# Up's last columns moved into gate's last tile, and the rest of up's last tile split over two halves of the array

## The edit

Up's last 32 columns (1344 to 1375) are laid behind gate's last 96, so that gate's last tile has 128 columns and its bank holds 32 columns of up in partitions 96 to 127. Up's last tile has 64 columns: for these, two of the four k steps write partitions 0 to 63 of up's bank and the other two write partitions 64 to 127, in turn. ScalarE copies the upper half out of PSUM ahead of silu, and VectorE adds it to the lower half, and multiplies in two parts. The LoRA matmuls of the last tiles are 12 and not 8. In VectorE's program, the scale steps of h's first row tile (h_scale) stand behind pair 5 and no longer behind f2.

```diff
@@ -86,8 +86,13 @@
             return ctx.enter_context(nc.semaphore(name))
 
 
-        wg = [sb(f"wg_{h}", [P, KH * F], F16) for h in ("hi", "lo")]
-        wu = [sb(f"wu_{h}", [P, KH * F], F16) for h in ("hi", "lo")]
+
+        w_gu = [sb(f"w_gu_{h}", [P, 2 * KH * F], F16) for h in ("hi", "lo")]
+        LAST_W = (P, 2 * FL - P)
+        UPPER = LAST_W[1]
+        assert UPPER == P // 2
+        wg = [w[:, 0:KH * (F - FL + LAST_W[0])] for w in w_gu]
+        wu = [w[:, KH * (F - FL + LAST_W[0]):] for w in w_gu]
         wd_both = sb("wd_both", [P, 2, KF, H], F16)
         wd = [wd_both[:, 0], wd_both[:, 1]]
 
...
@@ -289,7 +296,11 @@
         wsum = sb("wsum", [P, NP], F32)
         assert KF % 2 == 1
 
-        def gu_width(t, cnt):
+        def gu_width(rnd, n):
+
+            mat, t, cnt = PIECES[n]
+            if rnd == 0 and t == KF - 1:
+                return LAST_W["gu".index(mat)]
             return min(F, (t + cnt) * P) - t * P
 
 
...
-        def tile_at(t):
-
-            return 0 if t == KF - 1 else KH * FL + t * P * KH
+        def tile_at(c, t):
+
+            return 0 if t == KF - 1 else KH * LAST_W[c] + t * P * KH
 
         def split_dest(h, n):
             mat, t, cnt = PIECES[n]
             if mat == "d":
                 return wd[h][0:P if cnt == 2 else FL, t:t + cnt, :].rearrange("p k n -> p (k n)")
-            w = wg[h] if mat == "g" else wu[h]
-            return w[:, tile_at(t):tile_at(t) + KH * gu_width(t, cnt)]
-
-        def gu_tile(w, m):
-
-
-            M = P if m < KF - 1 else FL
-            return [w[:, tile_at(m) + k * M:tile_at(m) + k * M + P] for k in range(KH)]
+            c = "gu".index(mat)
+            return (wg, wu)[c][h][:, tile_at(c, t):tile_at(c, t) + KH * gu_width(0, n)]
+
+        def gu_tile(c, h, m):
+
+            M = P if m < KF - 1 else LAST_W[c]
+            return [(wg, wu)[c][h][:, tile_at(c, m) + k * M:tile_at(c, m) + (k + 1) * M] for k in range(KH)]
...
@@ -686,7 +696,45 @@
             def tiles(p):
                 return range(2 * p, min(2 * p + 2, KF))
 
+            def last_dense(bank, c, first=False):
+
+
+                to = banks[bank][c][:, 0:CH]
+                if first:
+                    pe.wait_ge(s_free, piece_for("gu"[c], KF - 1))
+                w_hi, w_lo = [gu_tile(c, h, KF - 1) for h in range(2)]
+                if c == 0:
+                    for k in range(KH):
+                        split_products(to, w_hi[k], w_lo[k], x_hi[:, k, :], x_lo[:, k, :], k == 0, False)
+                    return
+                for k in range(KH // 2):
+                    for n, (w, xs) in enumerate(((w_hi, x_hi), (w_hi, x_lo), (w_lo, x_hi))):
+                        for j in range(2):
+                            at = k + j * KH // 2
+                            pe.matmul(to[j * UPPER:(j + 1) * UPPER], w[at], xs[:, at, :], start=(k == 0 and n == 0),
+                                      stop=(j == 1 and k == KH // 2 - 1 and n == 2))
+
+            def last_lora(bank, c):
+                to = banks[bank][c]
+                for g in range(GRP):
+                    own = slice(g * TG, (g + 1) * TG)
+                    t = [tst_gu[:, g // 2, n, g % 2, :] for n in range(G2)]
+                    at = [b_col(n, KF - 1) for n in range(G2)]
+                    if c == 0:
+                        pe.matmul(to[0:FL, own], b_gu[0:LR, g, at[0]:at[0] + FL], t[0],
+                                  start=False, stop=(g == GRP - 1))
+                        mm = pe.matmul(to[FL:P, own], b_gu[0:LR, g, at[1] + UPPER:at[1] + FL], t[1],
+                                       start=False, stop=(g == GRP - 1))
+                    else:
+                        mm = pe.matmul(to[0:UPPER, own], b_gu[0:LR, g, at[1]:at[1] + UPPER], t[1],
+                                       start=False, stop=(g == GRP - 1))
+                return mm
+
             def dense_pair(p, bank, first=False):
+                if p == PAIRS - 1:
+                    for c in range(G2):
+                        last_dense(bank, c, first)
+                    return
                 for m in tiles(p):
                     for c in range(G2):
                         dense_tile(m, c, bank, False, first)
@@ -698,12 +746,19 @@
             def lora_pair(p, bank):
                 for m in tiles(p):
                     for c in range(G2):
-                        mm = lora_tile(m, c, bank, m in (2 * p + 1, KF - 1))
+                        if m == KF - 1:
+                            mm = last_lora(bank, c)
+                        else:
+                            mm = lora_tile(m, c, bank, m == 2 * p + 1)
                 mm.then_inc(s_gu, 1)
 
             def gate_up_pair(p, bank):
                 for m in tiles(p):
                     for c in range(G2):
+                        if m == KF - 1:
+                            last_dense(bank, c)
+                            mm = last_lora(bank, c)
+                            continue
                         dense_tile(m, c, bank, True)
                         mm = lora_tile(m, c, bank, True)
                 mm.then_inc(s_gu, 1)
...
@@ -1051,6 +1106,9 @@
                 act.wait_ge(s_gu, PAIRS * i + p + 1)
                 if not (fresh and p < 2):
                     act.wait_ge(s_alo, PAIRS * i + p - 1)
+                if p == PAIRS - 1:
+
+                    nc.scalar.copy(gact[0:UPPER, p % 2, 1], banks[bank][1][UPPER:P, 0:CH])
                 nc.scalar.activation(gact[0:M, p % 2, 0:n].rearrange("p a n -> p (a n)"),
                                      banks[bank][0][0:M, 0:n * CH], ACT.Silu, scale=gate_unscale).then_inc(s_silu, 1)
 
@@ -1341,8 +1399,17 @@
                 k = PAIRS * i + p + 1
                 dve.wait_ge(s_silu, k)
                 a = gact[0:M, p % 2, 0:n].rearrange("p a n -> p (a n)")
-                v.scalar_tensor_tensor(out=a, in0=banks[bank][1][0:M, 0:n * CH], scalar=gate_unscale * ACT_SCALE,
-                                       in1=a, op0=ALU.mult, op1=ALU.mult).then_inc(s_act, 1)
+                if n == 2:
+                    parts = [(a, banks[bank][1][0:M, 0:n * CH])]
+                else:
+                    half = gact[0:UPPER, p % 2, 1]
+                    v.tensor_tensor(half, banks[bank][1][0:UPPER, 0:CH], half, ALU.add).then_inc(s_usum, 1)
+                    dve.wait_ge(s_usum, i + 1)
+                    parts = [(a[UPPER:FL], banks[bank][0][FL:P, 0:CH]), (a[0:UPPER], half)]
+                for gate, up in parts:
+                    made = v.scalar_tensor_tensor(out=gate, in0=up, scalar=gate_unscale * ACT_SCALE,
+                                                  in1=gate, op0=ALU.mult, op1=ALU.mult)
+                made.then_inc(s_act, 1)
                 dve.wait_ge(s_act, k)
                 v.tensor_copy(act_hi[0:M, 2 * p:2 * p + n].rearrange("p a n -> p (a n)"), a).then_inc(s_ahi, 1)
 
@@ -1484,12 +1551,12 @@
                             a_d_lo(i)
                         if n == 4 and not last:
                             a_gu_lo(i + 1)
+                        if n == PAIRS - 1:
+                            h_scale(TILES * done, FSTEPS * done + NBLK, hbuf[:, 0], 0)
                     else:
                         h_block(FSTEPS * done + n, n, n % 2, bank, hbuf)
                         if n == 1 and not last:
                             b_lo_part(i + 3, 0, B_ALL)
-                        if n == NBLK - 1:
-                            h_scale(TILES * done, FSTEPS * done + NBLK, hbuf[:, 0], 0)
                         if n == NBLK:
                             if fresh:
                                 v.memset(qh_rows[:, :, F:], 0.0)
...
+    gate, up = flip("L0_cond_W_gate"), flip("L0_cond_W_up")
+    last_up = up.shape[1] - -up.shape[1] % P
...
+        "wgT": by_tiles(np.concatenate([gate, up[:, last_up:]], axis=1)), "wuT": by_tiles(up[:, :last_up]),
```

More of the change, by code:

```diff
@@ L155, in adaln_ffn @@
         kept_h, kept_qh_rows, kept_qhT, kept_xres = [], [], [], []
-        for n, (wide, rest, turned_rows) in enumerate(((wg[0], wg[1], b_hi), (wu[0], wu[1], b_lo))):
-            kept_h.append(wide[:, :].bitcast(F32).rearrange("p (s f) -> p s f", s=TILES))
+        for n, turned_rows in enumerate((b_hi, b_lo)):
+            wide, rest = [w[:, n * KH * F:(n + 1) * KH * F] for w in w_gu]
+            kept_h.append(wide.bitcast(F32).rearrange("p (s f) -> p s f", s=TILES))
             kept_qh_rows.append(rest[:, 0:QH].bitcast(BF16).rearrange("p (s f) -> p s f", s=TILES))
@@ L254, in adaln_ffn @@
         s_qh_tail = [sem(f"tail_qh{n}_made") for n in range(TAIL_N)]
+        s_usum = sem("up_halves_added")
         s_act = sem("act_made")
@@ L336, in piece_view, with piece_dram @@
                 return mem[0:P if cnt == 2 else FL, 0:cnt * H]
-            return mem[:, 0:KH * gu_width(t, cnt)]
-        def piece_dram(gT, uT, dT, n):
+            return mem[:, 0:KH * gu_width(rnd, n)]
+        def piece_dram(rnd, gT, uT, dT, n):
             mat, t, cnt = PIECES[n]
@@ L345, in piece_dram @@
```

(24 more changed lines are left out.)

## The program it belongs to

```python
gate = lora_add(einsum('bnh,fh->bnf', x, W_gate), x, A_gate, B_gate)   # H = 512 -> F = 1376
up = lora_add(einsum('bnh,fh->bnf', x, W_up), x, A_up, B_up)           # lora_add: + 0.5 * B[idx] @ (A[idx] @ x)
act = silu(gate) * up
y = lora_add(einsum('bnf,hf->bnh', act, W_down), act, A_down, B_down)

q = lambda v: clip(round(v * s), -128, 127) / s                        # s = 127 / max|v| of the row
g, u = q(y) @ ternary(w_gate).T, q(y) @ ternary(w_up).T
out = x + q(square(relu(g)) * u) @ ternary(w_down).T
```

## Where the time went without the edit

| | |
|---|---|
| time, median of 3 runs | 1052.09 us (1049.12 to 1053.41) |
| profiled execution | 1050.69 us, span 1048.8 us |
| mean granted TensorE clock | 0.995 |
| TensorE (PE) busy | 1021.8 us, 97% |
| VectorE (DVE) busy | 608.4 us, 58% |
| ScalarE (ACT) busy | 367.1 us, 35% |
| GpSimd (POOL) busy | 141.8 us, 14% |
| PE busy from 220 to 930 us | 710.0 of 710.0 us |
| DVE busy from 220 to 930 us | 406.7 of 710.0 us |

### Its profile

How to read it: one execution, slowest core, us unless ns; L and a number is a source line. 1 busy time by engine, 2 the same in 40 slices (tenths; PEclk the granted TensorE clock), 3 DMA queues, 4 the chain that set the end, 5 groups by cost and what they waited for, 6 DMA issues and landing times.

```text
span 1048.8 us, 25491 instructions
## 1 busy us (share of the span) xinstructions
PE 1021.8 (97%) x9899; PEld 711.7 (68%) x9899; DVE 608.4 (58%) x1356; ACT 367.1 (35%) x486; POOL 141.8 (14%) x104
## 2 busy tenths in 40 slices
PE   8799897999999999999999999999999999999997
PEld 7567674757668586775857668586675857768443
DVE  7663556583754827466383754837466383753586
ACT  5515544532414314141332414315142331412274
POOL 1402010111101011010111101011010111101050
PEclk9999999999999999999999999999999999999999
DMA  9969866644543463444545434463344445430233
GB/s 302 333 216 280 236 190 213 152 132 134 150 96 104 128 176 114 97 139 120 138 128 136 145 94 106 128 174 116 94 136 124 140 128 132 147 94 26 70 79 101
DMA packets 139405, 150.81 MB, mean 144 GB/s; under 512 B 72641, under 2 KB 112322, under 8 KB 137442
## 3 DMA queue, kind: packets, MB, share of 16 engines
q1 hardware_dynamic: 126482, 126.27, 44.3%
q10 hardware_dynamic: 12880, 23.96, 6.9%
HBM read 86.31 MB, written 8.39 MB: 90 GB/s over the span
## 4 chain that ended last, share of the span: by engine, by line
PE 83%; DVE 4%; SPq 4%; DMA 3%; ACT 3%; issue 2%; POOL 1%; ACTq 0%; POOLq 0%; DVEq 0%
PE ps_o L633 10%; PE ps_o L634 10%; PE ps_o L635 10%; PE ps_u L871 6%; PE ps_g L633 4%; PE ps_u L634 4%; PE ps_g L634 4%; PE ps_u L633 4%; PE ps_g L635 4%; PE ps_u L635 4%; PE ps_g L716 4%; PE ps_u L718 4%; DMA x_stage<-in_xc 1%; SPq L461 1%; PE ps_g L854 1%
## 5 line engine op out<-in xcount | busy, mean ns | idle before, releaser
L1623 POOL TENSOR_TENSOR act_area<-gact,act_area 128x512 f16<-128x512 f32 x96 | 122.4, 1275 | 846.3 <-DVE act_area L1347 846.3
L1344 DVE SCALAR_TENSOR_TENSOR gact<-ps_u,gact 128x512 f32<-128x512 f32 x64 | 43.8, 685 | 182.0 <-ACT gact L1054 182.0
L633 PE MATMUL ps_g<-x_hi,wg_hi 128*128 128x256 f16 x504 | 138.0, 274 | 0.5 <-DVE gact L1344 0.5
L633 PE MATMUL ps_o<-wd_both,act_area 128*128 128x512 f16 (+1 forms) x352 | 134.6, 382 | 3.9 <-DVE wd_both L1240 2.6
L634 PE MATMUL ps_g<-x_lo,wg_hi 128*128 128x256 f16 x504 | 137.9, 274 | 0.0
L635 PE MATMUL ps_g<-x_hi,wg_lo 128*128 128x256 f16 x504 | 137.9, 274 | 0.0
L633 PE MATMUL ps_u<-x_hi,wu_hi 128*128 128x256 f16 x504 | 137.4, 273 | 0.0
L635 PE MATMUL ps_u<-x_hi,wu_lo 128*128 128x256 f16 x504 | 137.4, 273 | 0.0
L634 PE MATMUL ps_u<-x_lo,wu_hi 128*128 128x256 f16 x504 | 137.4, 273 | 0.0
L635 PE MATMUL ps_o<-wd_both,act_area 128*128 128x512 f16 (+1 forms) x352 | 134.4, 382 | 0.0
L634 PE MATMUL ps_o<-wd_both,act_area 128*128 128x512 f16 (+1 forms) x352 | 134.3, 382 | 0.0
(11 more groups left out here) (243 smaller groups left out, 2115.9 us busy)
## 6 DMA issues: line engine op xcount, KB each, us to landing
b_raw<-in_b_all SPq DMA_DIRECT2D x120, 204.0 KB, 3.8
b_gu<-b_hi SPq DMA_DIRECT2D x30, 688.0 KB, 5.7
qhT_area<-in_a_d_all SPq DMA_DIRECT2D x128, 88.0 KB, 2.1
b_gu<-b_lo SPq DMA_DIRECT2D x15, 688.0 KB, 8.0
x_stage<-in_xc SPq DMA_DIRECT2D x15, 512.0 KB, 3.5
x_stage<-in_a_gu_all SPq DMA_DIRECT2D x112, 64.0 KB, 2.7
xres<-in_x SPq DMA_DIRECT2D x28, 256.0 KB, 2.8
out<-xres SPq DMA_DIRECT2D x28, 256.0 KB, 2.6
```

The lines of the kernel that those rows point to most:

```text
L633: pe.matmul(psum_out, l_hi, r_hi, start=first, stop=False)
L1344: v.scalar_tensor_tensor(out=a, in0=banks[bank][1][0:M, 0:n * CH], scalar=gate_unscale * ACT_SCALE, in1=a, op0=ALU.mult, op1=ALU.mult).the ...
L1623: nc.gpsimd.tensor_tensor(act_lo[0:M, 2 * p:2 * p + n].rearrange("p a n -> p (a n)"), gact[0:M, p % 2, 0:n].rearrange("p a n -> p (a n)"), ...
```

## Expected

TensorE, never idle from 220 to 930 us, was taken as the bound, its saving blocked by VectorE's late hand-over. +4 us over 12 chunks, less 1.5 to 2 from four, was summed to +1 to +2.5: 1053 us, range 1044 to 1058.

## On the chip

New time over old: 1.0135, so slower.

The changed kernel takes 1065.22 us (median of 4 runs, 1063.99 to 1067.55) where the kernel before takes 1052.07 us: 1.0135 times as long, 95% interval 1.0114 to 1.0155. It was forecast at 1053 us, between 1044 and 1058. It is slower.

The account below looks back on a forecast made before the run.

Parts of the forecast that it names:

- The halves overlap in pairs: TensorE, up's last tile: twelve matmuls on alternating column halves overlap in pairs, taking 0.65 to 0.8 us instead of 1.31.
- 0.05 to 0.1 us for gate's extra LoRA matmuls: TensorE, gate's last tile: the added LoRA matmuls were estimated to cost 0.05 to 0.1 us in each chunk.
- TensorE 0.45 to 0.6 us shorter a chunk: TensorE, each of 16 chunks: halves less extra LoRA save 0.45 to 0.6 us, 7 to 9 us if all shows.
- VectorE's chain moves by 1.35 us against 1.0 us of slack, and TensorE waits at the transposes: VectorE, scale steps through LoRA rows: about 1.35 us later, 1.0 us slack; 12 chunks each 0.35 us longer, +4 us.
- The other four chunks give back 1.5 to 2 us: The four chunks outside the 12 that wait: they save 1.5 to 2 us, part lost in their own waits.
- The sum, +1 to +2.5 us: Whole kernel: +4 us over 12 chunks, 1.5 to 2 back from the other four, about +1 to +2.5 us.
- The rival that a VectorE with room would let the saving show, about 1044 us: VectorE's chain takes up the shift, so TensorE's saving shows: about 1044 us; no chance of its own given.
- The way to slower that was named: VectorE's two dependent short operations cost 1.8 us, not 1.4: each of 12 chunks loses 0.8 us, about 1060 us.

## Afterwards

### Why the prediction was wrong

It forecast 1053 us, no change that counts, and 1065.22 was measured, 1.35% slower. The main cause: gate's eight LoRA matmuls, which alternate between an output of 96 columns and one of 32, take 1.13 us a chunk where four of 128 columns took 0.11. That turned what TensorE saves, 0.43 us without them, into a loss of 0.49 us, on the engine that bounds the kernel; with four of 128 columns in their place a chunk took 63.43 us and not 64.15. The second cause: VectorE's longer work on the last pair makes TensorE wait 0.63 us a chunk. Together they are 1.12 of the 1.15 us that a chunk got longer. Point by point:

- **The halves overlap in pairs: right.** The twelve matmuls of up's last tile, on alternating halves, were estimated at 0.65 to 0.8 us for 1.31; they take 0.68.
- **0.05 to 0.1 us for gate's extra LoRA matmuls: this is the step that failed.** They cost 1.02 us more, and up's four, now of 64 columns and put at nothing, 0.11 more. The prediction gave no row for this term; the LoRA matmuls of gate and up that the kernel before runs all have 128 columns, four in 0.11 us. With the same eight in a row of one width each they took 0.48 us, and that kernel 1.0046 times the time before; so 0.65 of the 1.02 us lie in changing back and forth between the widths. The Trainium skill, page "TensorEngine Tiling (Array Packing)", section Key Properties, says that a change of tiling mode drains TensorE. The trace agrees, as far as it goes: starts 0.12 to 0.16 us apart where the widths alternate, about 0.06 where they don't.
- **TensorE 0.45 to 0.6 us shorter a chunk: wrong in sign**, by that term. The last pair went from 1.54 to 2.03 us, counted from its first LoRA matmul. With gate's LoRA as four matmuls of 128 columns it took 1.11 us, 0.43 shorter.
- **VectorE's chain moves by 1.35 us against 1.0 us of slack, and TensorE waits at the transposes: right in kind, and the size depends on the first failure.** In the changed kernel the chain, VectorE's stretch from the b_lo operation in mid chunk to the LoRA rows that TensorE transposes, grew by 2.1 us, nearly all of it 1.56 for the four operations (1.4 were estimated) and 0.65 of waiting, which was put at nothing, for a pair that TensorE and ScalarE's extra copy deliver late. With the LoRA matmuls cheap this wait was gone, the chain grew by 1.4, and a chunk by 0.43 us where 0.35 was forecast; that kernel took 1.0057 times the time before.
- **The other four chunks give back 1.5 to 2 us: wrong.** The first three lost 1.9 us in the changed kernel. With gate's LoRA as four matmuls of 128 columns they ended 2.2 us later than before, with the widths grouped 1.5 us earlier: they vary by more than what was to be gained.
- **The sum, +1 to +2.5 us, does not follow from its own terms.** +4 us less 1.5 to 2 is +2 to +2.5, and whatever the four chunks lose in their own waits makes it more, not less. This is small beside the 13 us that were missed.
- **The rival that a VectorE with room would let the saving show, about 1044 us: right in kind, about half the size.** With four LoRA matmuls of 128 columns and one product on VectorE as before (the addition of up's halves and part of the LoRA left out), the kernel took 1047.38 us, 0.9948 times before, and 62.61 us a chunk for 63.0.
- **The way to slower that was named** (VectorE's operations at 1.8 us and not 1.4, 1060 us) was not what happened; they took 1.56.

Moving the scale steps of h behind the last pair, in VectorE's order, costs only together with VectorE's longer work. With that work short and the steps in their new place, in the kernel of 1047.38 us, TensorE's matmuls did not wait. With the longer work, putting the steps back alone took away the wait of 0.63 us: a chunk took 63.52 us and the kernel 1.0062 times the time before, which is TensorE's +0.49. Put back together with the cheap LoRA matmuls it took 1.0049 times and 63.32 us a chunk: down's products then wait 0.74 us for the last pair. VectorE's four operations fit in neither place.

What stays open: how the 0.37 us that the grouped LoRA matmuls still cost more than before divide into the changes of width that are left and the 96-column output itself, since no run had 96 split into 64 and 32. VectorE's work was not shortened with the dear LoRA matmuls kept, so its share alone is known only from the trace (the wait of 0.63 us). And a full version with cheap LoRA and short VectorE work was not built, as the 1047.38 us leave work out.

### What to carry to other kernels

Splitting the output columns of a matmul into two halves of the array with half of k each gave nearly twice the rate here (twelve in 0.68 us for 1.32), but count every other matmul that must now write the same bank: small ones that alternate between widths are paid for by the change and not by their columns, so put those of one width in a row. The two partial sums have to be added somewhere, and on an engine that is late at its hand-over even 0.4 us operations come through in full (0.82 us less of them made a chunk 0.82 us shorter); the busy share (58% here) does not tell that, the slack at the hand-over does. Before counting a saving on the bounding engine, look at both ends: what waits for the new work if it goes early in the other engine's queue, and what if it goes late.

### What the hardware showed that was not expected

- LoRA matmuls of K = 128 and 64 columns of input: eight alternating between outputs of 96 and 32 columns, 1.13 us; four and four, 0.48 us; four of 128 columns, 0.11 us when 128-column matmuls follow and 0.21 us when 64-column ones do.
- Column halves: two matmuls of 64x256 outputs start every 0.11 us (0.14 for the first two), and no change of half costs anything that the trace shows.
- VectorE's two products on 32 and 64 partitions have no wait between them, and still start 0.44 us apart (604.33 and 604.77), as far as operations behind a semaphore: splitting one product by partitions cost a whole operation. The Trainium skill, page "VectorE: DVE Perf Modes", section "Two Vector instructions with no wait between them", says that an operation is held until the earlier ones have finished where its output starts in another group of 32 partitions than the last one's; by that rule the second product is held, and the trace agrees.
